# Cross attentions: second quartet of heads masked one head later, second query half three heads later; first weights loaded from a second queue

**Profile.** One profiled execution on the slowest core, in us unless ns is written; L12 is line 12 of the kernel. 1 busy time (PEld: TensorE's weight loads), 2 busy tenths in 40 slices (PEclk: granted clock), 3 DMA queues, 4 the chain that ended last, 5 costly groups with the idle time before them and its releaser, 6 DMA issues.

```text
span 289.5 us, 5317 instructions; the slowest of 8 cores (286.6 to 289.5 us)
## 1 busy us (share of the span) xinstructions
PE 241.9 (84%) x1831; PEld 198.6 (69%) x1831; DVE 180.3 (62%) x469; ACT 138.8 (48%) x405; POOL 27.2 (9%) x68
## 2 busy tenths in 40 slices
PE   2997699875999999995486699899888797889886
PEld 1765478745999999974264388678776555568765
DVE  2555579767377866757747996433454465689630
ACT  2281178625244445554911899223472064178712
POOL 0002200020000000011201442000100100100010
PEclk9998779998699999999559555699999998899999
DMA  6999999964078999999000000000000000000000
GB/s 141 212 212 301 303 305 310 310 229 165 0 248 264 273 324 333 272 328 333 27 0 1 0 5 0 0 3 0 0 2 0 0 2 1 2 1 2 2 0 16
DMA packets 23033, 35.67 MB, mean 123 GB/s; under 512 B 1960, under 2 KB 19568, under 8 KB 22384
## 3 DMA queue, kind: packets, MB, share of 16 engines
q1 hardware_dynamic: 23008, 35.35, 40.5%
HBM read 35.23 MB, written 0.11 MB: 122 GB/s over the span
## 4 chain that ended last, share of the span: by engine, by line
PE 56%; DVE 17%; ACT 12%; issue 10%; POOL 3%; DMA 2%; SPq 1%; ACTq 0%; POOLq 0%; DVEq 0%
PE ring L781 9%; PE turned L704 8%; PE attn_out L792 7%; PE ring L622 7%; ACT P L897 7%; PE ring L760 4%; PE ring L681 4%; PE attn_out L767 2%; PE turned L598 2%; PE attn_out L740 2%; ACT P_turned L918 2%; DVE negm L1191 2%; DVE P_turned L1218 2%; POOL nrm L998 2%; DVE keys_self L1137 2%
## 5 line engine op out<-in xcount | busy, mean ns | idle before, releaser
L704 PE MATMUL turned<-ident,P 112*125 112x112 f32 (+1 forms) x208 | 42.1, 325 | 5.6 <-ACT P L907 2.8
L704 PEld LDWEIGHTS turned<-ident,P 112*125 112x125 f32 (+1 forms) x208 | 33.4, 208 | 15.3 <-DVE P_turned L1218 5.3
L897 ACT ACTIVATE P<-ring,negm 112x112 f32<-112x112 f32 (+1 forms) x80 | 34.7, 447 | 16.8 <-DVE negm L1191 16.1
L1191 DVE TENSOR_REDUCE negm<-ring 112x1 f32<-112x375 f32 (+1 forms) x44 | 24.5, 561 | 10.5 <-PE ring L689 5.4
L1218 DVE TENSOR_TENSOR P_turned<-turned,P_turned 125x336 f16<-125x336 f32 (+1 forms) x44 | 23.4, 532 | 7.6 <-ACT P_turned L918 7.6
L681 PE MATMUL ring<-keys_context_plain,keys_self 128*112 128x375 f16 x96 | 23.0, 357 | 3.1 <-DVE keys_self L1137 2.5
L781 PEld LDWEIGHTS ring<-hT,late_w 128*128 128x128 f32 x192 | 24.8, 202 | 0.2
L998 POOL TENSOR_TENSOR nrm<-nrm,neghalf 112x1 f32<-112x1 f32 x11 | 6.2, 568 | 196.8 <-DVE nrm L1063 196.8
L781 PE MATMUL ring<-hT,late_w 128*128 128x112 f32 x192 | 24.5, 284 | 0.0
L918 ACT ACTIVATE P_turned<-turned 125x336 f16<-125x336 f32 (+1 forms) x44 | 21.0, 478 | 2.6 <-PE turned L704 2.5
L897 ACT ACTIVATE P<-ring,negm,dmul 112x112 f32<-112x112 f32 (+1 forms) x32 | 17.7, 564 | 7.0 <-POOL negm L1006 7.0
(11 more groups left out here) (184 smaller groups left out, 487.6 us busy)
## 6 DMA issues: line engine op xcount, KB each, us to landing
late_w<-in_L_xattn_e_w_dram SPq DMA_DIRECT2D x12, 1024.0 KB, 13.3
ff_w<-in_L_xattn_e_w_dram SPq DMA_DIRECT2D x2, 1024.0 KB, 14.9
attn_w<-in_L_xattn_e_w_dram SPq DMA_DIRECT2D x2, 1024.0 KB, 7.9
late_w<-in_L_xattn_wkv_dram SPq DMA_DIRECT2D x1, 2048.0 KB, 12.1
ff_w<-in_L_xattn_ff_w_dram SPq DMA_DIRECT2D x1, 2048.0 KB, 11.4
rows<-in_rows_dram SPq DMA_DIRECT2D x1, 1680.0 KB, 17.3
ff_w<-in_L_xattn_ff_w_dram SPq DMA_DIRECT2D x1, 1024.0 KB, 16.2
attn_w<-in_L_xattn_wq_dram SPq DMA_DIRECT2D x1, 1024.0 KB, 12.6
```

Of the source, the lines that this page charges most:

```text
L704: last = pe.transpose(TP[j % 2][0:w, i * T:(i + 1) * T], P[0:T, j % NP, i * w:(i + 1) * w], ident[0:T, 0:T])
L897: last = act.activation(P[0:T, j % NP, cs], frm[0:T, cs], ACT.Exp, bias=negm[:, j % 4, i:i + 1], scale=scale, accum_out=sums[:, parity(L), ...
L1191: dve.tensor_reduce(negm[:, j % 4, 0:L.per], src, AX.X, ALU.max, negate=True).then_inc(s["max_done"], 1)
```

**Timings so far.**

| what | value |
|---|---|
| timed, median of 3 | 292.22 us |
| the profiled execution's own time | 291.35 us |
| its span, slowest core | 289.5 us (cores 286.6 to 289.5) |
| TensorE matmul busy | 241.9 us, 84% |
| VectorE busy | 180.3 us, 62% |
| ScalarE busy | 138.8 us, 48% |
| chain of waits that ended last | PE 56%, DVE 17%, ACT 12%, issue 10%, POOL 3%, DMA 2% |
| beats (L598) | 61 matmuls, median 353 ns |

**Task.**

```
x = ln(x + attn(x, x, causal));  x = ln(x + attn(x, ctx));  x = ln(x + moe(x))        # block 0 (L0sa, L0ca, experts)
x += attn_quant(ln(x), ln(x));   x += attn_quant(ln(x), ctx);  x += geglu_ff(ln(x))    # block 1 (L1a1, L1a2, L1ff)
x = wide_attn(ln(x), ln(ctx)[:112], causal) + x                                        # block 2 (L2at, heads of 64)
x += attn(ln(x), ln(x), causal); x += attn(ln(x), ctx);     x += gelu_ff(ln(x))        # block 3 (L3sa, L3ca, L3ff)

def attn(q_in, kv_in):
    Q, K, V = q_in @ wq + bq, kv_in @ wk + bk, kv_in @ wv + bv      # 16 heads
    a = softmax(Q K^T / sqrt(16));  return (a V) @ wo + bo
```

**Change tried.** Four edits: the order of `q` and `qm` within the three cross attentions; the beats at the end of five attentions are dropped and stay only in L0ca and L3ca; the small table computations (`tables`, seven VectorE instructions) stand ahead of the first projections and not between heads of L0sa; the first two weights are issued from ScalarE's queue, ahead of its other work, and one small load (`identh`) moves behind the first weights.

```diff
-        later = {1: [("qm", L, 0, 1), ("q", L, 1)], 4: [("qm", L, 1, 0)], 6: [("qm", L, 1, 1)]}
+        later = {2: [("qm", L, 0, 1)], 4: [("q", L, 1)], 5: [("qm", L, 1, 0)], 7: [("qm", L, 1, 1)]}
...
-    if L.cross or L.wide:
-        return out + [("beat", L, 3), ("fin", L, 1), ("tro", L, 1), ("beat", L, 2), ("wo", L)]
-    return out + [("wh", L), ("fin", L, 1), ("tro", L, 1), ("beat", L, 2), ("wo", L)]
+    last = [("fin", L, 1), ("tro", L, 1), ("wo", L)]
+    if L in (L0CA, L3CA):
+        last[2:2] = [("beat", L, 2)]
+        last[0:0] = [("beat", L, 3)]
+    return out + ([] if L.cross or L.wide else [("wh", L)]) + last
...
-    out = attention_steps(L0SA, after=[("cols", None)], fill=[[("tables", None)] + k0[0], k0[1], v0[0]])
+    out = attention_steps(L0SA, after=[("cols", None), ("tables", None)], fill=[k0[0], k0[1], v0[0]])
...
                 sp.dma_start(ident[:], t["ident"]).then_inc(s["ident_in"], 16)
-                load(sp, L0_ATTN[1])
                 sp.dma_start(cols[:], t["cols"]).then_inc(s["cols_in"], 16)
-                load(sp, L0_ATTN[0])
                 sp.dma_start(ident16[:], t["ident16"]).then_inc(s["half_in"], 16)
                 sp.dma_start(causal16[:], t["causal16"]).then_inc(s["half_in"], 16)
-                sp.dma_start(identh[:], t["identh"]).then_inc(s["half_in"], 16)
...
                 sp.dma_start(eb2[:], t["L0_xattn_e_b2"]).then_inc(s["route_in"], 16)
+                sp.dma_start(identh[:], t["identh"]).then_inc(s["route_in"], 16)
...
             def _(act):
 
+                for name in (L0_ATTN[1], L0_ATTN[0]):
+                    load(act, name)
                 act.wait_ge(s["pad_done"], 1)
```

More of the change, by code:

```diff
@@ L529, in scores_in, with load @@
             return L.per * L.keys
-        def load(sp, name):
-            sp.dma_start(weight[name], t[name].rearrange("(k p) n -> p k n", p=128)).then_inc(w_in[name], 16)
+        def load(eng, name):
+            eng.dma_start(weight[name], t[name].rearrange("(k p) n -> p k n", p=128)).then_inc(w_in[name], 16)
         def load_expert(sp, e):
@@ L672, in _ @@
                         if L is L0SA and n == 0:
-                            pe.wait_ge(s["half_in"], 16 * 3)
+                            pe.wait_ge(s["half_in"], 16 * 2)
                             pe.wait_ge(s["pad_done"], 1)
@@ L796, in _ @@
                     elif kind == "bt":
-                        pe.wait_ge(s["route_in"], 80)
+                        pe.wait_ge(s["route_in"], 96)
                         pe.transpose(to[:, 0:128], b1[:].rearrange("p a j -> p (a j)"), ident[:]).then_inc(s["ring_full"], 1)
@@ L1289, in _ @@
                         dve.wait_ge(s["b1_high"], 1)
-                        dve.wait_ge(s["half_in"], 16 * 3)
+                        dve.wait_ge(s["route_in"], 96)
                         dve.tensor_tensor(b1_parts[64:128, :], frm[64:128, 0:128], b1_parts[64:128, :], ALU.subtract
@@ L1321, in _ @@
                         wait_full(dve, key)
-                        dve.wait_ge(s["route_in"], 80)
+                        dve.wait_ge(s["route_in"], 96)
                         dve.tensor_tensor(lg[:], frm[0:T, 0:E], rb_row[:], ALU.add).then_inc(ring_mark(key), 1)
```

**Predicted.** No single engine was taken to bound the kernel, but the chain of waits. Gains of 1.3 + 0.8 + 1.8 + 1.4 = 5.3 us, less 0.7 us, gave 287.6 us, 8 times in 10 between 285.2 and 290.2.

**Effect.** The edit saved 0.6% of the run time.

The changed kernel takes 290.31 us (median of 6 runs, 289.82 to 291.35) against 292.22 us; the ratio is 0.994, with a 95% interval of 0.9914 to 0.9966. A second set of 12 runs on another occasion gave 290.82 us against 292.05 us, ratio 0.9968 (0.9937 to 0.9999). The range of the prediction ended at 290.2 us.

What follows compares the result with a forecast made beforehand.

Steps and rivals of the forecast that it cites:

- The term for the loads: At the start, issuing the query weight about 1.4 us and the key weight about 0.9 us earlier gains 1.3 us.
- The term for the tables: In the first attention, table computations holding ScalarE 0.95 us move into the wait for weights, gaining 0.8 us.
- The term for the order: In three cross attentions, the second row maximum follows the first at once, gaining 0.6 us each, 1.8 us in all.
- The term for the beats: Dropped beats gain 0.6 us in the quantised cross attention, 0.6 in the wide attention, 0.2 ahead of output projections.
- the way to the other side: Fewer matmuls keep the clock at half some 14 us longer in feed-forward layer or wide attention, costing 7 us: 294.6 us.
- The allowance of 0.7 us for the next wait: Taken off the summed gain for what the next wait swallows, such as the row table's arrival or the value projections.

**Why the prediction was wrong.**

It forecast 287.6 us, a gain of 4.6 us: four terms of 1.3, 0.8, 1.8 and 1.4 us less an allowance of 0.7. The change gained 1.9 us in the first set of runs and 1.2 us in the second. What failed most are the terms for the new order and for the dropped beats, 3.2 us together, of which next to nothing came.

**The main cause of the gain is the start**: the first two weights issued from ScalarE's queue, and the table computations moved out of the middle of the first attention. With the start's edits alone the kernel took 290.28 us, 0.996 of before (0.9934 to 0.9985), and the mean span over all cores and runs fell by 1.15 us. The changed kernel, with everything, took 290.82 us in the second set, and its mean span was 1.36 us below that of before.

**The term for the loads, 1.3 us for issuing the first two weights earlier from a second queue, was mis-sized: it gave 0.6 us.** The first scores started at a median of 9.32 us in place of 9.93. The step that failed was to count the 1.4 us by which the query weight is issued earlier as time by which the chain starts earlier, with the other loads unchanged. (It was the fifth load issued before, and not the fourth as the prediction says; the 1.4 us are right.) The weights and the small loads compete: the identity matrix, still issued at 1.18 us, landed so that the first transposition started at 5.45 us on core 0, where it had started at 3.20 us on core 6 before (medians over cores 5.29 and 3.77). The Trainium skill, "DMA: Bandwidth & Descriptors", section "Issuing engines are not separate DMA queues", says that DMAs started by different engines run on the same 16 DMA engines and interleave, and that a second issuer saves only the time it takes to issue. The trace agrees: the gain is of the size of one or two issues (0.43 to 0.49 us each), and the bytes came no faster: from the query weight's issue to its landing it took 5.1 us after and 5.05 us before (medians over cores). With the identity matrix put first on the second queue its transposition started at 3.3 to 4.1 us, but the first scores only at 9.86 us, since now the query weight came last again, and the kernel took 291.93 us.

**The term for the tables, 0.8 us for taking them out of the middle of the first attention, fits the trace.** From the first scores to the end of the first attention the median core took 17.03 us before and 16.24 us after; ScalarE's 0.95 us wait for the tables is gone. No run moved the tables alone.

**The term for the order, 0.6 us for each of three cross attentions, in which the second row maximum no longer stands behind masks and the second query half, was wrong.** With the order alone changed the kernel took 291.82 us, 0.9988 of before (0.9965 to 1.0012), and its mean span did not fall. The prediction read VectorE's 0.86 us and ScalarE's 1.03 us of idling behind head 1 as time to be won, and took off a part for the work that comes later. It should have taken off nearly all of it: from the first row maximum to the last the new order gains 0.1 us in the quantised cross attention (16.70 us in place of 16.79) and in that of the last block (17.09 in place of 17.19), and in that of the first block nothing that stands out from the differences between cores. Nine heads in, VectorE has done the same masks, maxima and second half in either order, and only its idle time counts. That was moved, not removed: in the quantised attention VectorE waited 1.00 us at head 4 for the second half's projection, which takes 1.19 us at half clock where it took 0.59 us at full clock before, and ScalarE then idled 0.55 us. On a core where the first maximum came at the same 6.68 us into the layer, the second came 1.3 us sooner, the ninth 0.33 us later and the last 0.08 us sooner. Whether the order gives a few tenths when the start is faster isn't settled: with the old order put back in the changed kernel the mean span was 0.22 us longer and the time 0.75 us, with intervals that overlap.

**The term for the beats, 1.4 us for the filling matmuls dropped at the ends of five attentions, was right about one layer and wrong in the sum.** The wide attention got 0.57 us shorter, as forecast (0.6), on every core. In the quantised cross attention the path from the last product to the transposition did get shorter, from 0.99 to 0.53 us, but nothing was kept: the feed-forward layer behind it took 19.08 us in place of 18.56. TensorE was busy for only 0.89 of 2.00 us at the end of the attention, where the beats had kept it busy for 1.76, and the granted clock was at half, 1.2 GHz, for the first 2 us of the layer, where before it stood at 0.89 of full. With the beats put back in the changed kernel that layer took 18.66 us again. This is what the prediction told as the way to the other side, but as a rare and large event (7 us); it is small (0.5 us) and happened on all eight cores, where with the beats three of eight had it. With the beats put back in the changed kernel the mean span was 286.86 us against 286.77, and the time 290.52 us against 290.82: dropping them gains nothing. Dropped alone from the kernel before they made it slower, 293.33 us, 1.0047 (1.0021 to 1.0074), though the mean span rose by only 0.20 us. In those runs the cores differed more from each other, and the slowest sets the time; that the missing beats cause it isn't shown, as the changed kernel's cores differ no more without them than with them.

**The allowance of 0.7 us for the next wait** was too small: the order and the beats lost about 3 us between them and the loads 0.7. What came, 0.6 + 0.8 + 0.2 us, is 1.6 us, between the two measured gains. One such next wait is in the trace: on a core whose first scores started at 8.15 us, TensorE stood for 0.97 us at the first attention's output projection, until just behind the landing of its weight at 22.4 us.

**What to carry to other kernels.**

Idle time of an engine at a pipeline's fill is won only if the total of work and waits up to the point where the pipeline is full gets smaller; a reordering within an engine that is nearly full has to be summed to there. Issuing a load earlier on a second queue moves the loads beside it: list all that must be in before the first result, and expect the last of them to set it. Matmuls that only fill a gap can be dropped where the clock stays up, but where the clock is already at half, look at the first microseconds of the next layer before counting their time as gain.

**What the runs showed of the hardware.**

The length of the routing and expert layer was not spread evenly: on the eight cores of the kernel before it was 61.7 us three times, 63.3 twice and 64.4 to 64.6 three times. The granted clock behind the routing differs between cores that run the same instructions. First core 6, then core 2 of the kernel before, the same 4 us; behind the length stand busy time and instructions of TensorE's matmuls and weight loads, VectorE, ScalarE and GpSimd, then the granted clock, the DMA share and GB/s:

```profile
74.00:78.00 4.00, 4.00 (x23) 3.90 (x22) 0.00 (x0) 0.10 (x1) 0.00 (x0) 0.58 0.00 0
```

```profile
74.00:78.00 4.00, 4.00 (x38) 3.98 (x37) 2.24 (x4) 1.66 (x3) 0.00 (x0) 1.00 0.00 0
```

Core 6 has 0.58 there and takes 64.45 us, core 2 has 1.00 and 61.70 us. Both had idled during the routing alike: from 68 to 72 us TensorE was busy for 0.91 us on each; but from 70 to 72 us the granted clock was 0.64 on core 6 and 1.00 on core 2. With eight cores and the slowest setting the time, such steps of 1.6 and 2.7 us are larger than any part of this change was measured to be, so the mean span over cores and runs told the parts apart better than the time did.

How the clock stands when a layer starts makes the same kind of step. With only the order changed, the quantised cross attention took 34.7 us on six cores and 34.2 us on two; on one of the six the granted clock was 0.50 in its first 2 us, on one of the two 0.90. From its first row maximum to its last all eight took 16.7 us.
